# Constant matmuls in the attention of layers 0 to 2, layer 3's keys in layer 1's tail, shared experts between routing steps

## The diff under test

Counts of constant matmuls are set anew in all layers, with new ones per tile in the attention of layers 0, 1 and 2, behind tokens and queries of layer 1's group 0, and behind layer 3's scores; in all there are 304 for 224. Layer 3's keys and values get buffers of their own (`kT3`, banks 4 and 5 for the products) and are made by `last_context` in layer 1, right behind layer 2's. In layer 2 the parts of the shared experts get steps of their own (`PART_AT`): four parts of group 0 at steps 17 to 20, the others from 24, two of them in one step. The exponential of layer 2's picked logits moves from step 23 behind all parts.

```diff
+        kT3 = sb("kT3", [P, P])
...
-                   logits=10, pick=11, ranks=12, scatter=12, place=13, next_context=20),
+                   logits=10, pick=11, ranks=12, scatter=12, place=13),
...
-        BUSY_VALUES = [{15: 6}, {14: 2, 15: 3}, {13: 2, 14: 2, 15: 2}]
-        BUSY_TOKENS = [{}, {}, {}, {0: 1, 1: 1, 2: 1, 3: 1}]
-        BUSY_QUERIES = [{}, {}, {}, {0: 2, 1: 2, 2: 2, 3: 2}]
+        BUSY_VALUES = [{2: 1, 3: 3, 4: 2, 7: 6, 8: 1, 15: 8}, {**{n: 1 for n in range(2, 13)}, 13: 2, 14: 3, 15: 4},
+                       {**{n: 1 for n in range(2, 7)}, 13: 2, 14: 2, 15: 2}]
+        BUSY_TOKENS = [{}, {0: 3}, {}, {0: 1, 1: 3, 2: 2, 3: 2}]
+        BUSY_QUERIES = [{}, {0: 8}, {}, {0: 2, 1: 2, 2: 2, 3: 2}]
+        BUSY_SCORES3 = {0: 4, 1: 1, 2: 1, 3: 1}
         BUSY_VALUES3 = 1
-        BUSY_ROUTED = [{}, {2: 3, 3: 3}, {2: 2, 3: 3}, {0: 2, 1: 2, 2: 2, 3: 3}]
-        BUSY_LOGITS = [{2: 14}, {2: 5, 3: 6}, {2: 2, 3: 6}, {0: 1, 1: 2, 2: 5, 3: 6}]
-        BUSY_RANKS = [{}, {2: 5, 3: 10}, {2: 3}, {2: 4, 3: 12}]
-        BUSY_BEFORE_LOOP = [8, 22, 0, 24]
-        BUSY_AT_FIRST = 0
+        BUSY_ROUTED = [{}, {2: 3, 3: 3}, {2: 2}, {0: 2, 1: 2, 2: 2, 3: 3}]
+        BUSY_LOGITS = [{2: 14}, {2: 6, 3: 6}, {}, {0: 1, 1: 2, 2: 5, 3: 6}]
+        BUSY_RANKS = [{}, {2: 5, 3: 12}, {}, {0: 2, 1: 2, 2: 4, 3: 20}]
+        BUSY_BEFORE_LOOP = [16, 14, 14, 24]
+        BUSY_AT_FIRST = 8
...
-        FIRST_PART = [20, 0, 24, 0]
+        PART_AT = [list(range(20, 32)), [], [17, 18, 19, 20, 24, 24, 25, 26, 27, 28], []]
...
-                at = s - behind - FIRST_PART[l]
-                if part is not None and 0 <= at < len(shared_parts(l)):
-                    part(l, *shared_parts(l)[at])
+                for at, (g, i) in zip(PART_AT[l], shared_parts(l)):
+                    if part is not None and at + behind == s:
+                        part(l, g, i)
...
+            def last_context():        # PE
+                pe.wait_ge(Z["c_kT"], 3)
+                pe.matmul(bank[4][:, 0:P], WK[3], ctxT[:], start=True, stop=True).then_inc(Z["c_k"], 1)
+                for b in range(B):
+                    pe.matmul(bank[5][0:KEYS, b * P:(b + 1) * P], ctxT[:, b * KEYS:(b + 1) * KEYS], WV[3],
+                              start=True, stop=False)
+                    last = pe.matmul(bank[5][0:KEYS, b * P:(b + 1) * P], ones[:, 0:KEYS],
+                                     rows[0:1, R["bv3"]:R["bv3"] + P], start=False, stop=True)
+                last.then_inc(Z["c_v"], 1)
...
                 if l == 1:
                     next_context(l, 0)
+                    last_context()
...
+            def last_context():        # ACT
+                act.wait_ge(Z["c_k"], 4)
+                act.activation(kT3[:], bank[4][:, 0:P], ACT.Identity, bias=C["bv3"]).then_inc(Z["c_kT"], 1)
...
-                    (at["tokens_r"], GROUPS, copy_routed),
-                    (at["pick"] + PERIOD[l] * (NG - 1), (0,) if l == 2 else (), exp_of_picked)], shared)
+                    (at["tokens_r"], GROUPS, copy_routed)], shared)
...
                 rest_of_parts(l, shared)
+                if l == 2:
+                    exp_logits(l)
+                    preload(ACT.Silu)
...
+            def last_context():        # DVE
+                dve.wait_ge(Z["c_v"], 4)
+                dve.tensor_copy(v3[:].rearrange("p b d -> p (b d)"), bank[5][0:KEYS, :]).then_inc(Z["c_blk"], 1)
```

More of the change, by code:

```diff
@@ L628, in context @@
                 pe.matmul(out[:, 0:P], WK[l], src[:], start=True, stop=True).then_inc(Z["c_k"], 1)
-                if l < 3:
-                    for b in range(B):
-                        keys = ctxR[:, 1 if l == 1 else 0, b].rearrange("p j k -> p (j k)")
-                        last = pe.matmul(bank[6][:, b * P:(b + 1) * P], keys, WV[l], start=True, stop=l != 0)
-                        if l == 0:
-                            last = pe.matmul(bank[6][:, b * P:(b + 1) * P], ones[:],
-                                             rows[0:1, R["bv0"]:R["bv0"] + P], start=False, stop=True)
-                else:
-                    for b in range(B):
-                        pe.matmul(bank[6][0:KEYS, b * P:(b + 1) * P], src[:, b * KEYS:(b + 1) * KEYS], WV[l],
-                                  start=True, stop=False)
-                        last = pe.matmul(bank[6][0:KEYS, b * P:(b + 1) * P], ones[:, 0:KEYS],
-                                         rows[0:1, R["bv3"]:R["bv3"] + P], start=False, stop=True)
+                for b in range(B):
+                    keys = ctxR[:, 1 if l == 1 else 0, b].rearrange("p j k -> p (j k)")
+                    last = pe.matmul(bank[6][:, b * P:(b + 1) * P], keys, WV[l], start=True, stop=l != 0)
+                    if l == 0:
+                        last = pe.matmul(bank[6][:, b * P:(b + 1) * P], ones[:],
+                                         rows[0:1, R["bv0"]:R["bv0"] + P], start=False, stop=True)
+                last.then_inc(Z["c_v"], 1)
+            def last_context():
+                pe.wait_ge(Z["c_kT"], 3)
+                pe.matmul(bank[4][:, 0:P], WK[3], ctxT[:], start=True, stop=True).then_inc(Z["c_k"], 1)
+                for b in range(B):
+                    pe.matmul(bank[5][0:KEYS, b * P:(b + 1) * P], ctxT[:, b * KEYS:(b + 1) * KEYS], WV[3],
+                              start=True, stop=False)
+                    last = pe.matmul(bank[5][0:KEYS, b * P:(b + 1) * P], ones[:, 0:KEYS],
+                                     rows[0:1, R["bv3"]:R["bv3"] + P], start=False, stop=True)
                 last.then_inc(Z["c_v"], 1)
@@ new lines, in context @@
+                dve.wait_ge(Z["c_kT"], l + 1)
+                if l == 0:
+                    dve.tensor_copy(router0_b[:], bank[5][:, 3 * P:3 * P + E])
+                for b in range(B):
+                    dve.tensor_tensor(kblk[:, b],
+                                      kT[:, b * KEYS:(b + 1) * KEYS].unsqueeze(1).to_broadcast([P, HEADS, KEYS]),
+                                      headmask[:].unsqueeze(2).to_broadcast([P, HEADS, KEYS]), ALU.mult)
+                dve.wait_ge(Z["c_v"], l + 1)
@@ new lines, in context @@
+                for b in range(B):
+                    last = dve.tensor_tensor(
+                        vblk[:, b, :, 0:HC * HD].rearrange("p c (j d) -> p c j d", j=HC),
+                        bank[6][:, b * P:(b + 1) * P].rearrange("p (c j d) -> p c j d", c=NC, j=HC),
+                        chunkmask[:].unsqueeze(1).unsqueeze(3).to_broadcast([P, NC, HC, HD]), ALU.mult)
+                last.then_inc(Z["c_blk"], 1)
+            def last_context():
+                dve.wait_ge(Z["c_v"], 4)
+                dve.tensor_copy(v3[:].rearrange("p b d -> p (b d)"), bank[5][0:KEYS, :]).then_inc(Z["c_blk"], 1)
```

34 lines of the change are left out of this document (7 added, 27 removed).

## The computation

```python
for l in range(4):
    x = x + tanh(g_xattn[l]) * attention_l(layernorm(x), ctx)   # l = 1: queries from layernorm(layernorm(x)), keys from layernorm(ctx)
    x = x + tanh(g_ffn[l]) * experts_l(layernorm(x))
# attention 0, 1, 2: 16 heads of 8, 32 keys per batch (2: with a mask); attention 3: one head of 128,
#   v = ctx @ Wv + bv;  softmax((xn @ Wq + bq) @ v.T) @ v
# experts 0: top 2 of 8, silu(x Wg) * (x Wu) @ Wd, and one shared expert for every token
# experts 1: top 2 of 8, 256 rows at most for each expert and choice, gelu(x w1) @ w2
# experts 2: top 2 of 8, as 0, and two shared experts for every token
# experts 3: top 1 of 8, gelu(x W1 + b1) @ W2 + b2
```

## Baseline

| | us |
|---|---|
| median of 3 runs | 698.18 |
| lowest, highest | 695.52, 699.17 |
| the profiled execution | 695.84 |
| its span | 694.0 |
| PE busy | 590.9 (85%) |
| DVE, ACT, POOL busy | 406.1, 293.6, 293.4 |
| mean granted clock of PE | 0.927 |

### Its profile

How to read it: one execution, slowest core, us unless ns; L and a number is a source line. 1 busy time by engine, 2 the same in 40 slices (tenths; PEclk the granted TensorE clock), 3 DMA queues, 4 the chain that set the end, 5 groups by cost and what they waited for, 6 DMA issues and landing times.

```text
span 694.0 us, 13651 instructions
## 1 busy us (share of the span) xinstructions
PE 590.9 (85%) x3946; PEld 455.4 (66%) x3946; DVE 406.1 (59%) x1637; ACT 293.6 (42%) x732; POOL 293.4 (42%) x354
## 2 busy tenths in 40 slices
PE   5788879799947889989995889888899998898991
PEld 3366755599923667659993456654799855655991
DVE  3665764588856767342224886745588676653443
ACT  3446524144415554324441555442344345433660
POOL 3111477366631015477552201467266611272551
PEclk9979999999979988599998999999999999779996
DMA  8990011323255000022224100012233140012214
GB/s 260 230 418 31 17 39 43 82 78 89 76 158 216 1 0 32 17 72 71 75 58 130 42 1 2 24 43 84 58 89 90 44 122 1 0 50 79 61 50 129
DMA packets 56200, 54.88 MB, mean 79 GB/s; under 512 B 8216, under 2 KB 50992, under 8 KB 55072
## 3 DMA queue, kind: packets, MB, share of 16 engines
q1 hardware_dynamic: 48288, 39.75, 19.8%
q0 software_dynamic: 7840, 14.25, 6.3%
...
## 4 chain that ended last, share of the span: by engine, by line
PE 55%; DVE 10%; issue 10%; POOL 8%; ACT 6%; DMA 5%; DVEq 4%; SPq 1%; POOLq 0%; ACTq 0%
PE bank L894 16%; PE bank L906 11%; POOL slots L570 6%; PE bank L727 5%; PE bank L711 4%; ACT pay L989 2%; DVE x L1569 2%; PE bank L613 2%; PE bank L882 2%; PE bank L849 2%; PE bank L672 2%; PE bank L851 2%; PE bank L685 2%; PE bank L866 2%; DVE stat L1159 2%
## 5 line engine op out<-in xcount | busy, mean ns | idle before, releaser
L600 POOL DMA_INDIRECT result<-xn,row x133 | 131.3, 987 | 111.2 <-DVE row L1519 98.7
L570 POOL DMA_INDIRECT slots<-pay,pos x112 | 110.9, 990 | 60.9 <-issue 32.8
L533 POOL TENSOR_TENSOR rstd<-spread,minus_half 128x4 f32<-128x4 f32 (+1 forms) x33 | 34.2, 1036 | 211.0 <-DVE spread L1152 178.6
L894 PE MATMUL bank<-xnT,gat 128*128 128x128 f32 x808 | 109.9, 280 | 1.1 <-DVE gat L1528 1.1
L906 PE MATMUL bank<-w,hsh 128*128 (+1 forms) x752 | 106.3, 276 | 2.9 <-DVE hsh L1535 1.1
L894 PEld LDWEIGHTS bank<-xnT,gat 128*128 128x128 f32 x808 | 99.4, 194 | 2.4 <-ACT xnT L1082 1.3
L906 PEld LDWEIGHTS bank<-w,hsh 128*128 128x128 f32 x752 | 94.8, 192 | 4.0 <-issue 3.0
L613 PE MATMUL bank<-onesb 128*128 128x512 bf16 x224 | 68.3, 444 | 16.2 <-DMA pay<-result 16.2
L727 PEld LDWEIGHTS bank<-vblk,probT 128*128 128x128 f32 x384 | 51.2, 201 | 38.0 <-issue 25.1
L727 PE MATMUL bank<-vblk,probT 128*128 128x36 f32 x384 | 51.6, 282 | 13.7 <-ACT probT L1029 10.6
L1546 DVE COPY xn<-bank 128x128 f32<-128x128 f32 x110 | 31.4, 286 | 50.0 <-PE bank L906 40.3
...
## 6 DMA issues: line engine op xcount, KB each, us to landing
...
```

The lines of the kernel that those rows point to most:

```text
L570: pool.indirect_dma_start(out=(slots1[k] if l == 1 else slots)[:, :], out_offset=bass.IndirectOffsetOnAxis(ap=pos[:, t, k:k + 1], axis=0), ...
L600: pool.indirect_dma_start(out=result[:, :], out_offset=bass.IndirectOffsetOnAxis(ap=row[:, s % TURN:s % TURN + 1], axis=0), in_=ysb[:, s % ...
L894: last = pe.matmul(bank[2 + p][:, c * P:(c + 1) * P], weights[:, c * P:(c + 1) * P], xgT[:, p, :], start=True, stop=True)
```

## A guess before measuring

Matmul speed on PE, often at half clock, was taken as the bound, with POOL's scatters bounding most routing. Terms sum to -8.5 us from 695.84, so 687.3; half of the median's 2.3 excess gives 688.5, own range 684 to 692.

## On the chip

Faster: a run takes 1.5% less time than it did.

The changed kernel took 688.48 us (median of 4, 684.74 to 696.33) against 698.67 (median of 4, 695.52 to 701.09): a ratio of 0.985, 95% interval 0.981 to 0.990. Measured twice more, it came to 0.990 (0.986 to 0.994) and 0.991 (0.988 to 0.995). The changed kernel's own executions lie from 684.7 to 696.4 us, so the gain is 0.9 to 1.5%, 6 to 10 us; the forecast (688.5 from 698.18) was 1.4%. Of the profiled executions, the first after has a span of 683.0 against 694.0, 11.0 less; the forecast for that pair was 8.5.

The account below looks back on a forecast made before the run.

Parts of the forecast that it names:

- Layer 0, attention: Layer 0's attention: three half-clock stretches mostly vanish, less four products without a wait; -3.2 us, ends -4.2 and +0.85.
- Layer 0, before the loop: Ahead of layer 0's loop: 8 more products hidden in a wait keep its first 3.3 us at full clock; -1.1 us.
- Layer 1, start: Layer 1's start: 3 and 8 new products during waits for ACT remove a half-clock stretch; -1.0 us, ends -1.5 and +0.3.
- its two falls: Layer 1, falls at 251.2 and 258.1: half gone, -1.35 us, against 1.3 for per-tile products; about 0.
- Layer 1, routing: Layer 1's routing from 275.1: half of at most 8.0 us lost to half clock comes back; -4.0, ends -8.0 and +0.4.
- Layer 2, the move: Layer 2's shared parts between routing steps: POOL waits 2.1 us for the spread, tail gains 0.7; net +1.4.
- rival 5: Layer 2's table switch: as forecast, but with a drain making the Silu 1.4 us later; 690 us, chance 0.05.
- Layer 3: Layer 3: stretch from 582.3 gives 1.2 us less 0.2 for products, the long one from 599.4 nothing; -1.0.
- rivals, 1: Layers 0 and 1: clock holds through layer 1's routing and attention, layer 0's falls all vanish; 682 us, chance 0.17.
- Rival 2: Layer 1 behind its start: the clock does not hold there; -2.8 us in all, 694 us, chance 0.20.
- Rival 4: Whole kernel: clock falls only move to other places, nothing gained; 698 us, chance 0.06.
- rival 3: All layers: products keep no fall away and cost where PE has no wait; +5.9 us, 703 us, chance 0.07.

Follow-up runs that it names:

- order alone: The changed kernel with constant-product counts of layers 0, 1, 3 and layer 2's attention as before, except 14 ahead of layer 1's loop; ratio to before 0.998.
- parts behind ranks: The changed kernel with layer 2's first four shared parts at steps 20, 20, 22, 22 instead of 17, 18, 19, 20; ratio to before 0.990.
- layer 2 back: The changed kernel with layer 2's shared parts, exp and constant products as before, layer 3's keys staying in layer 1; ratio to before 0.987.

## Review

### Why the prediction was right, and where not

The total was right, in part because errors cancelled, and that the first median meets 688.5 to 0.1 us is luck: by the two later ratios it would be 691 to 692 for 698.18, the upper edge of the forecast's own range. The worst sized terms were layer 1's attention, layer 1's routing and the move in layer 2.

**Layer 0, attention (-3.2, ends -4.2 and +0.85).** A is 80.19 and 81.76 with the old counts and 76.5 on the mean of twelve profiles with the new: -4.5, slightly beyond the end (against before's one profile alone -3.7). No fall was left in 7 of the 12 (A of 75.4 to 76.2), one in three (76.8 to 77.1), two in two (78.5). The mechanism is right, the term was too small by 1.3.

**Layer 0, before the loop (-1.1).** From the last scatter to layer 1's first sum it is 73.42 before and 72.58 after, -0.84, but 70.94 with the old counts in "order alone". The products were not hidden in the wait as reckoned, in the first profile: the loop's first transpose came 6.64 us after the last scatter's start, 5.85 before. The fall at the loop's start is gone in all twelve profiles with the 16 products, but in "order alone" with its 8 as well. So the gain is not shown to be the products'.

**Layer 1, start (-1.0) and its two falls (0).** B fell by 3.8 where the two terms had 1.0, and to 60.8 to 61.3 in all ten profiles that have both groups of products. I had counted half of the falls as gone and charged ten products at 0.22. In fact all of those were gone, each time, and as far as one profile each tells the two terms can't be added: each group alone gives nothing (64.42, 64.39).

**Layer 1, routing (-4.0, ends -8.0 and +0.4).** The first pair of profiles gives -4.5 and seems to confirm it, but it does so with the whole stretch gone, where -4.0 stood for half of it and -8.0 for all. The other runs don't: C is 49.3 on the mean of the ten profiles with the new counts and 51.93, 49.20 and 48.64 with the old ones at its end. About -0.6, with single executions from 47.4 to 52.8. What failed is the step that took the half-clock stretch of one execution as a property of the kernel.

**Layer 1's tail, layer 3's keys (0).** Right: from layer 1's last scatter to layer 2's first sum it is 58.20 before and 58.16 after.

**Layer 2, attention (+0.4).** D went from 64.05 to 64.60; 64.27 without the per-tile products. Right in size, below the spread. The reading that this layer's attention has no stretch at half clock was wrong, though: it overlooked the one from 374.1, which takes in the layer's first 4.7 us, as it did the one of 10.2 us from 196.6 at layer 1's start. They stand before and after alike, so the sum hardly suffers.

**Layer 2, the move (+1.4: 2.1 at POOL, -0.7 in the tail).** The mechanism at POOL was right and too small: the wait for the spread is 2.49 at that root, in the forecast 2.1, but E grew by 3.6, in the other two executions by 4.9 and 5.2, some of it the clock's. Positions, which I had called covered by eight scatters, were late as well, and for these the four parts ahead of group 2's ranks are the cause ("parts behind ranks" takes E back to 46.3). The tail has the wrong sign: F is 7.65, 5.89 and 8.67 for 6.36. The step that failed was "the loop's start now set by POOL". Behind the shared parts stood DVE's tables, PE's wait for them and 14 products, and the last of these I had not costed at all. E and F together are on the mean of three profiles 56.9, 3.5 more than with layer 2 back and 5.6 more than before, and G gives 0.3 to 0.7 of it back.

The drain of rival 5 isn't there: after the table load at 444.30 of 1.28 us the Silu began at 445.99, 0.41 us later, and that wait was for PE. The Trainium skill ("ScalarE: Activation LUTs", section "What ACT_TABLE_LOAD costs") would have it 1.38 us later; the trace doesn't agree. In the tail, where ACT waited for nobody, the exponential began at 472.47 behind a load from 471.17 to 472.45.

**Layer 3 (-1.0).** H fell by 1.5, the bound, and is 45.6 to 45.7 in 8 of 11 profiles with the new counts and 46.6 to 47.0 in the others, against 47.11 and 46.83. The mechanism holds: the fall 22.5 us into the layer (582.3; 23.5 in "order alone") is in none of the 11, and the three longer ones have one of 10 us or more from 34 us in instead. That its last stretch would not change was right: first to last scatter is 20.84 before and 20.87 after, although the stretch at half clock there was 7 us long where it had been 17.

**Signs.** Clock 1.00 over 30 to 64 us and at layer 0's loop: yes. POOL's waits for positions in layer 1: 5.7, not 3. A new wait of about 2 us for the spread: 2.49. The loop of layer 2 released by the DMA: no, by PE.

Of the rivals, 1 (all falls gone, 682) is what the first profile's clock shows for the falls counted in layers 0 and 1, but not its price (routing -4.5, not -8.0), and the next two don't show it. Rival 2 (no hold in layer 1 behind its start, 694) is wrong on the attention, where B is 3.3 to 3.8 shorter than before in all ten profiles, and near the truth on the routing, where the mean gives 0.6; the later totals lie between it and the forecast. Rival 4 (nothing gained) and rival 3 (slower) fall with the three ratios, all below 1 beyond their intervals, and with A and B.
